# Three transposes placed behind the values call, and a weight test spread over the weight banks

**Profile.** How to read it: one execution, slowest core, us unless ns; L and a number is a source line. 1 busy time by engine, 2 the same in 40 slices (tenths; PEclk the granted TensorE clock), 3 DMA queues, 4 the chain that set the end, 5 groups by cost and what they waited for, 6 DMA issues and landing times.

```text
span 1768.7 us, 31589 instructions
## 1 busy us (share of the span) xinstructions
PE 1669.5 (94%) x9496; PEld 1086.3 (61%) x9496; DVE 1257.9 (71%) x2422; ACT 1118.2 (63%) x2122; POOL 1397.8 (79%) x903
## 2 busy tenths in 40 slices
PE   5787999999999999999999999999999999999986
PEld 4343666666666666666666666666666666666654
DVE  5655777777777777777777777777777777777643
ACT  1444667666666766666676666667666666766643
POOL 0365888888898888888988888898888889888883
PEclk9898999999999999999999999999999999999998
DMA  5555455445545544554554455455445544544200
GB/s 121 97 98 101 85 112 119 85 95 115 110 98 109 121 84 97 118 107 95 108 121 87 95 116 108 99 103 121 89 96 113 109 103 98 122 91 97 62 24 24
DMA packets 117115, 174.79 MB, mean 99 GB/s; under 512 B 18240, under 2 KB 54720, under 8 KB 116928
## 3 DMA queue, kind: packets, MB, share of 16 engines
q1 hardware_dynamic: 116928, 172.62, 47.5%
HBM read 53.02 MB, written 16.78 MB: 39 GB/s over the span
## 4 chain that ended last, share of the span: by engine, by line
PE 56%; issue 16%; POOL 11%; ACT 8%; DVE 6%; DMA 1%; SPq 0%; POOLq 0%; DVEq 0%; ACTq 0%
PE ps_f L698 10%; PE ps_st L623 9%; PE ps_f L712 9%; PE ps_pv L638 8%; PE ps_s L602 8%; POOL x L429 4%; POOL tile_sum L417 4%; PE ps_m L649 4%; ACT probs L819 3%; POOL hid_lo L447 3%; PE ps_m L680 2%; DVE row_neg L1003 2%; ACT x L838 1%; PE ps_m L669 1%; DVE hid L1060 1%
## 5 line engine op out<-in xcount | busy, mean ns | idle before, releaser
L1003 DVE TENSOR_REDUCE row_neg<-ps_s 128x1 f32<-128x512 f32 x1024 | 694.2, 683 | 299.0 <-PE ps_s L602 291.8
L819 ACT ACTIVATE probs<-ps_st 128x512 f32<-128x512 f32 x1024 | 602.1, 600 | 299.3 <-PE ps_st L623 252.6
L417 POOL TENSOR_TENSOR tile_sum<-tile_sum,probs 128x1024 f32<-128x1024 f32 x256 | 608.6, 2396 | 6.6 <-ACT probs L819 6.6
L623 PE MATMUL ps_st<-g_stack,k_stack 100*128 100x512 f32 x1024 | 451.5, 442 | 4.2 <-issue 3.5
L602 PE MATMUL ps_s<-k_stack,g_stack 98*128 98x512 f32 x1024 | 413.6, 405 | 29.5 <-DMA g_stack<-c_rows 11.9
L698 PE MATMUL ps_f<-x_t,gu_hi 128*128 128x512 f32 x1536 | 424.0, 399 | 5.4 <-DVE tanh_g L1050 3.2
L413 POOL TENSOR_TENSOR tile_sum<-probs 128x1024 f32<-128x1024 f32 x128 | 304.0, 2395 | 88.6 <-ACT probs L819 87.8
L698 PEld LDWEIGHTS ps_f<-x_t,gu_hi 128*128 128x128 f32 x1536 | 287.2, 189 | 80.8 <-DVE tanh_g L1050 6.2
L623 PEld LDWEIGHTS ps_st<-g_stack,k_stack 100*128 100x128 f32 x1024 | 194.7, 190 | 193.3 <-issue 137.7
L638 PE MATMUL ps_pv<-probs,x_v 128*32 128x512 f32 x2048 | 276.6, 613 | 0.0
L447 POOL TENSOR_TENSOR hid_lo<-hid,hid_hi 128x512 fp32r<-128x512 f32 x192 | 246.4, 1292 | 22.6 <-ACT hid_hi L860 22.6
(11 more groups left out here) (113 smaller groups left out, 1610.8 us busy)
## 6 DMA issues: line engine op xcount, KB each, us to landing
k_stack<-xt SPq DMA_DIRECT2D x256, 128.0 KB, 2.5
g_stack<-gt_hi SPq DMA_DIRECT2D x128, 256.0 KB
x_a<-in_L_attn_x SPq DMA_DIRECT2D x32, 512.0 KB, 7.7
k_stack<-xt SPq DMA_DIRECT2D x256, 64.0 KB, 2.1
g_stack<-gt_lo SPq DMA_DIRECT2D x64, 256.0 KB
x_v<-in_L_attn_x SPq DMA_DIRECT2D x64, 256.0 KB, 6.1
x_r<-in_L_attn_x SPq DMA_DIRECT2D x32, 512.0 KB, 7.0
out_x<-x SPq DMA_DIRECT2D x32, 512.0 KB, 2.6
```

Of the source, the lines that this page charges most:

```text
L417: nc.gpsimd.tensor_tensor(total, total, probs[:, here % RING, heads, :], ALU.add).then_inc(add_done, 1)
L623: mm(ps_st[:, j % 2, :], k_stack[0:ROWS, slot, k * P:(k + 1) * P], g_stack[0:ROWS, slot, :], start=True, stop=True).then_inc(st_ready, 1)
L819: nc.scalar.activation(probs[:, here % RING, j, :], ps_st[:, j % 2, :], ACT.Exp).then_inc(exp_done, 1)
L1003: v.tensor_reduce(row_neg[:, g, j, q:q + 1], ps_s[:, q % 2, :], AX.X, ALU.max, negate=True).then_inc(max_done, 1)
```

**Starting point.**

- time, median of 3 runs: 1771.89 us (1771.05 to 1776.8)
- the profiled execution's own time: 1770.49 us
- its span in the trace: 1768.7 us
- TensorE busy: 1669.5 us, 94%
- VectorE busy: 1257.9 us, 71%
- ScalarE busy: 1118.2 us, 63%
- GpSimd busy: 1397.8 us, 79%
- chain that ended last: PE 56%, issue 16%, POOL 11%, ACT 8%, DVE 6%, DMA 1%

**Computes.**

```python
q, k, v = [einsum('bshr,hdr->bshd', einsum('bshd,hrd->bshr', xh, V), U) + b for U, V, b in ...]
attn = softmax(einsum('bqhd,bkhd->bhqk', q, k) / DH ** 0.5)
x = layernorm(x + einsum('bhqk,bkhd->bqhd', attn, v).reshape(b_, s_, D))
h = silu(x @ wg.T) * (x @ wu.T)          # w_gate, w_up, w_down are integers / 127
x = layernorm(x + h @ wd.T)
```

**Modification.**

`transpose_sums` (blocks 2 and 6) and the second `transpose_x` (block 4) are issued behind `values` rather than between score tiles 1 and 2; their readers `high_x`, `low_x` and `invert_sums` move accordingly. In block 5 ScalarE's `high_hidden` goes behind `copy_c`. VectorE reduces each bank of low weights when it is made, and only the nine partial results at the end of block 17; the test product stands in block 18, TensorE reads the flag after that block rather than after block 23, and the rest of the program begins with block 19.

```diff
             def sum_low_weights():
                 pe.wait_ge(lo_max_done, 1)
-                mm(ps_f[0:1, 0, 0:1], lo_max[:, 0:1], sum_into[:, 0:1], start=True, stop=False)
-                mm(ps_f[0:1, 0, 0:1], lo_max[:, 1:2], sum_into[:, 0:1], start=False, stop=True).then_inc(flag_mm, 1)
+                mm(ps_f[0:1, 0, 0:1], lo_max[:], sum_into[:, 0:1], start=True, stop=True).then_inc(flag_mm, 1)
...
-                    if i % 4 == 0 and number > 0:
+                    if i == 0 and number > 0:
                         transpose_x(s, i)
-                    if i % 4 == 2:
-                        transpose_sums(s, i)
                     key_scores(s, i, 2)
                     scores(s, i, 2)
                     if i % 4 == 1:
                         make_c(s, i)
+                    if number == FLAG_BLOCK:
+                        sum_low_weights()
                     values(s, i)
                     if i % 4 == 1:
                         prob_sums(s, i)
+                    if i == 4:
+                        transpose_x(s, i)
+                    if i % 4 == 2:
+                        transpose_sums(s, i)
...
-            blocks(Step(2), False)
+            step, upto = divmod(FLAG_BLOCK + 1, BLOCKS)
+            blocks(Step(step), False, range(upto))
             pe.wait_ge(flag_done, 1)
...
+                blocks(Step(step), general, range(upto, BLOCKS))
+                for s in range(step + 1, NB + 5):
...
-                    if i % 4 == 0 and (s.trip is not None or s.c * BLOCKS + i > 0):
+                    if i == 0 and (s.trip is not None or s.c > 0):
                         high_x(s, i)
-                    high_hidden(s, i)
+                    if i != 5:
+                        high_hidden(s, i)
                     exps(s, i, 2)
+                    if i == 4:
+                        high_x(s, i)
                     if i % 4 == 1:
                         copy_c(s, i)
+                    if i == 5:
+                        high_hidden(s, i)
+                    if i % 4 == 1:
                         copy_sums(s, i)
...
                 v.tensor_tensor(lo, ps_f[:, bank % 2, :], hi.bitcast(F32), ALU.subtract).then_inc(prep_t_lo, 1)
+                dve.wait_ge(prep_t_lo, bank + 1)
+                v.tensor_reduce(lo_part[:, bank:bank + 1], lo.bitcast(F32), AX.X, ALU.max,
+                                apply_absolute_value=True).then_inc(lo_part_done, 1)
...
-                dve.wait_ge(prep_t_lo, PREP_BANKS)
-                v.tensor_reduce(lo_max[:, 0:1], gu_lo[:].rearrange("p w k n -> p (w k n)").bitcast(F32), AX.X, ALU.max,
-                                apply_absolute_value=True)
-                v.tensor_reduce(lo_max[:, 1:2], wd_lo[:].rearrange("p k n -> p (k n)").bitcast(F32), AX.X, ALU.max,
-                                apply_absolute_value=True).then_inc(lo_max_done, 1)
+                dve.wait_ge(lo_part_done, PREP_BANKS)
+                v.tensor_reduce(lo_max[:], lo_part[:], AX.X, ALU.max).then_inc(lo_max_done, 1)
...
-                    if i % 4 == 0 and (s.trip is not None or s.c * BLOCKS + i > 0):
+                    if i == 0 and (s.trip is not None or s.c > 0):
                         low_x(s, i)
-                    if i % 4 == 2:
-                        invert_sums(s, i)
                     maxima(s, i, 2)
...
+                    if i % 4 == 2:
+                        invert_sums(s, i)
+                    if i == 4:
+                        low_x(s, i)
                     maxima(s, i, 3)
```

More of the change, by code:

```diff
@@ L192, in build @@
         minus_half = sb("minus_half", [P, T])
-        lo_max = sb("lo_max", [P, 2])
+        lo_part = sb("lo_part", [P, 3 * KD * HT * P // BANK])
+        lo_max = sb("lo_max", [P, 1])
         flag = sb("flag", [1, 1])
@@ L216, in build @@
         prep_t_lo = sem("prep_t_lo")
+        lo_part_done = sem("lo_part_done")
         lo_max_done = sem("lo_max_done")
@@ L278, in build @@
         PREP_BANKS = 3 * KD * HT // BANK_BLOCKS
+        FLAG_BLOCK = 2 * PREP_BANKS
         GU_BANKS = 2 * KD * HT // BANK_BLOCKS
@@ L717, in half_ffn, with blocks @@
                         last.then_inc(y_ready, 1)
-            def blocks(s, general):
-                for i in range(BLOCKS):
+            def blocks(s, general, part=range(BLOCKS)):
+                for i in part:
                     number = s.c * BLOCKS + i
@@ L752, in blocks @@
                         transpose_weights(number // 2)
-                    if s.trip is None and number == 2 * PREP_BANKS + 4:
-                        sum_low_weights()
             pe.wait_ge(ones_copied, RING)
@@ L758, in _ @@
             blocks(Step(1), False)
-            blocks(Step(2), False)
+            step, upto = divmod(FLAG_BLOCK + 1, BLOCKS)
+            assert step == 2
+            blocks(Step(step), False, range(upto))
             pe.wait_ge(flag_done, 1)
@@ L763, in rest @@
             def rest(general):
-                for s in range(3, NB + 5):
+                blocks(Step(step), general, range(upto, BLOCKS))
+                for s in range(step + 1, NB + 5):
                     blocks(Step(s), general)
@@ L1094, in blocks @@
                         low_x1(s, i, 1)
+                    if s.trip is None and s.c * BLOCKS + i == FLAG_BLOCK:
+                        dve.wait_ge(flag_mm, 1)
+                        v.tensor_copy(flag[:], ps_f[0:1, 0, 0:1]).then_inc(flag_done, 1)
+                    if i % 4 == 2:
+                        invert_sums(s, i)
+                    if i == 4:
+                        low_x(s, i)
                     maxima(s, i, 3)
@@ L1104, in blocks @@
                         low_weights(number // 2)
[L1105 to L1109, removed]
+                        if number == 2 * PREP_BANKS - 1:
+                            largest_low_weights()
             for s in range(PEEL):
```

**Effect.** Change in run time: +1.1%.

The changed kernel took 1791.09 us (median of 4 runs, 1789.33 to 1797.91) against 1771.85 us before: 1.0111 times as long, 95% interval 1.0087 to 1.0135.

What follows compares the result with a forecast made beforehand. TensorE was taken to bound the kernel between fill and drain; 1.11 us a step over about 31 steps (34 us) plus 3 us made 37 us, or 1735 us, forecast as 1738 us after some loss, between 1726 and 1757 us.

Steps and rivals of the forecast that it cites:

- wait for the copy of c: Block 5: the product of the sums stops waiting for ScalarE's copy of c, saving 0.64 us a step.
- x's transposes would save 0.31 us: Block 4: values cover 0.23 us of waiting for the shared bank; a cheaper tile switch saves 0.08 us.
- the sums' transposes would save 0.08 us each: Behind values the tile switch is paid anyway, so each moved transpose saves 0.08 us, 0.24 us a step for three.
- Some will be lost: Block 4: x's low part comes about 1 us later, close ahead of g in block 5; forecast 1738 instead of 1735 us.
- The adverse path: Block 7: late copies into k_stack and g_stack make scores wait some 1.5 us a step; near 1781 us, slower with 0.05.
- 3 us of gain from VectorE's two long reductions: Block 20, once: TensorE's 5.08 us stop goes, nine short reductions share VectorE's idle fill time; 3 us gained.

**Why the prediction was wrong.**

**Main cause.** The second transposes of x were put behind the values call, so x's low part was ready about 1.1 us later in block 4. That part starts a chain in SyncE's queue, eight copies of x into k_stack and then four into g_stack, which takes 13.9 us to its last landing and on which the first score tile of block 7 waits. Before, the chain had 0.64 us to spare (median of 27 steps). Now the tile starts 0.09 us behind the last landing in every step, and it comes 1.41 us later behind block 6's last tile than before. This move alone, made in the kernel before, gave 1791.5 us against 1771.5 us; the full change gave 1791.1 us; the full change without the move gave 1758.4 us. With the move kept and four of the eight copies of x left out of the queue it took 1750.4 us.

**The gains in place were right.** The prediction said that the product of the sums would lose its wait for the copy of c, 0.64 us a step: block 5 got 0.59 us shorter. It said that x's transposes would save 0.31 us: block 4 got 0.32 us shorter. It said that the sums' transposes would save 0.08 us each: in block 2 the tiles from the second to the next block's first took 3.92 us against 3.99 us.

**The step that failed** was "Some will be lost", with which I took 3 us off the sum of 37 us because x's low part would be ready about 1 us later. The delay was right (1.08 us), its cost was not: it became a wait at the end of the queue that ate the 1.1 us saved in each step and more. The adverse path that the prediction named, scores of block 7 waiting about 1.5 us in every step for the copies into g_stack, is what happened: block 7's first score tile came 1.41 us later behind block 6's last one (2.81 us against 1.40 us, medians). I gave it a chance of 0.05 because TensorE showed no wait there before. A missing wait does not say how large the slack is. The slack was to be had from the trace before: in the step looked at, the last piece of g_stack landed at 925.25 us and the tile that reads it started at 925.90 us. The time forecast for that path, 1781 us, was still 10 us short: the fill, by which the first steps up to block 28 are meant, was 5.6 us longer in the profiled execution, not 3 us shorter.

**Why the gains didn't help either.** Once block 7 waits on a chain that starts in block 4, whatever TensorE saves between block 4 and block 7 is added to the wait. From block 4's first tile to block 7's there were 18.80 us before and 19.24 us both with the move alone and with the full change. The move alone left 1.94 us ahead of block 7; with the other parts of the change on top block 5 was 0.81 us shorter (3.24 us against 4.05 us) and the distance ahead of block 7 0.87 us longer (2.81 us). Both kernels took the same time within 0.5 us. Even with x in its old place 0.33 us a step of the new order's gain went into that wait. When four of the eight copies of x were left out of the queue and the order kept, the wait was gone in every step and the kernel took 1750.4 us. That is 21 us of gain, where the prediction's terms made 37 us: GpSimd's low part of the hidden values became a wait of 0.45 us a step, some 14 us in 31 steps.

**The weights.** The prediction took 3 us of gain from VectorE's two long reductions leaving block 20. Made alone, this part of the change gave 6.6 us. The stop of 5.08 us shrank to 0.16 us, and at block 28 the kernel was 3.6 us ahead. That this is near the 3 us forecast is in part luck: at the start of block 24, behind the stop and the branch, it was 1.3 us ahead, and 2.8 us came in block 24, which ran at the lower clock level before (granted clock 0.50) and at the upper one now (1.00). Another 2.4 us came behind the last score tile. Before that run I had expected the nine small reductions to cost more than the stop, and that was wrong: with eight of them done, no delay was left at the start of block 16 (104.04 us, before 104.14 us). In the full change this gain is lost with the rest. Its fill is 5.6 us behind at block 28 (192.39 us against 186.77 us); without x's move it is 3.0 us ahead (183.81 us), and with x's move alone 7.4 us behind. So the move makes the fill longer. By which wait is not shown, as the clock changes its level at other places in each of these fills.

**What stays open.** By their steps (51.83 us the full change, 51.87 us x's move alone) and by the fill (1.8 us) the full change should end about 3 us ahead of x's move alone, and it measured equal. Its profiled execution had two steps of 56.3 us, 8.9 us over the median together: the copies landed 1.8 and 1.9 us late, TensorE waited over 3 us, and the granted clock stood at its lower level for 6.8 us behind each wait. Why the copies were late in these two steps, and whether such steps come in the other executions, isn't seen. Nor was it tried whether the queue's issue or the copies' transport sets the 13.9 us: leaving out four copies shortened both.

**What to carry to other kernels.**

Before an instruction is moved back on the busiest engine, follow what it feeds through the other queues to the next instruction that waits for it, and read from landings and starts how much time lies between. An idle time of zero at that wait can mean a slack of well under a microsecond: here it was 0.64 us in the median, and a delay of 1.08 us made the kernel 20 us longer. And where a stage waits on a chain that starts some stages earlier, savings between the two count only down to that chain's length; start the chain earlier first, then save.

**What the runs showed of the hardware.**

TensorE's granted clock fell behind long waits. Behind waits of 3.05 and 3.18 us the granted clock stood at 0.50 for 6.8 us each time, and score tiles took 0.63 us rather than 0.40 us. Behind the usual wait of the changed kernel (1.26 us in the median) it stayed at 1.00. In the kernel before it stood at 0.50 behind the stop of 3.49 us at the branch.

The copies into g_stack fill the DMA engines. The changed kernel in three stretches (columns: PE, PEld, DVE, ACT and POOL busy us with counts, TensorE's clock, DMA share, GB/s):

```profile
883.00:888.00 5.00, 4.98 (x31) 2.42 (x29) 4.56 (x9) 4.09 (x8) 4.58 (x4) 1.00 0.48 118
890.00:896.00 6.00, 5.60 (x30) 3.38 (x28) 4.12 (x7) 5.11 (x11) 5.92 (x5) 1.00 1.10 134
897.00:899.00 2.00, 2.00 (x15) 1.83 (x16) 1.47 (x3) 0.26 (x1) 2.00 (x2) 1.00 0.97 381
```

While g and c are spread (890 to 896 us) the DMA share is at its top at 134 GB/s. From 897 to 899 us, behind the last landing in g_stack, when the loads of x that were issued next run, about the same share moves 381 GB/s: the copies into g_stack took about three times as long for a byte. It is not simply that they go from SBUF to SBUF. The copies of x into k_stack do so as well (883 to 888 us) and moved 118 GB/s with a share of 0.48, so they took about half as long for a byte as those of g. No run here separates what makes the difference.

The landing lags far behind the issue. All four copies into g_stack were issued by 890.79 us (890.08 and 0.71) and the last landing came at 896.87 us, 6.1 us later, while the 8 KB copies of the maxima took a median of 1.9 us. The Trainium skill, page "DMA: Bandwidth & Descriptors", section "Queues, rings and completion order", says that the increment of a semaphore lands only after all earlier writes of that DMA engine, so that the 16 KB of c can't count as done ahead of the g copies on the same engines. No run here shows that by itself, since the landings of g and of c count on one semaphore.

The stop at a branch on a loaded value differed from kernel to kernel. It was 3.49 us in block 24 before and 3.58 us there with x's move alone. Behind block 18 it was 3.46 us with the weight test alone, 2.65 us in the full change, 1.67 us with x in its old place and 1.74 us with the shorter queue. What sets it is not shown.
